# Causal mask of transposed attention scores: mask rows in the contraction and four 32x32 tile products in place of one full product

**Profile.** How to read it: one execution, slowest core, us unless ns; L and a number is a source line. 1 busy time by engine, 2 the same in 40 slices (tenths; PEclk the granted TensorE clock), 3 DMA queues, 4 the chain that set the end, 5 groups by cost and what they waited for, 6 DMA issues and landing times. The chain is left out here.

```text
span 1215.0 us, 19798 instructions
## 1 busy us (share of the span) xinstructions
PE 1064.6 (88%) x6630; PEld 601.1 (49%) x6630; DVE 733.9 (60%) x1542; ACT 595.9 (49%) x1133; POOL 466.4 (38%) x692
## 2 busy tenths in 40 slices
PE   5599999999999995499999925999999974999996
PEld 3244554544455442356655513666666652455554
DVE  2668878778787762733332323777777752466756
ACT  3157667676776663023333304444444304767742
POOL 2444635445464310268788843333333201000000
PEclk9599999999999998599999967999999996999999
DMA  3522424324252202456676651011111022001101
GB/s 133 107 46 28 84 41 82 64 67 96 35 102 54 47 29 85 141 134 139 156 160 131 134 108 44 6 41 40 40 41 40 18 82 77 1 27 44 35 26 44
DMA packets 73684, 85.31 MB, mean 70 GB/s; under 512 B 12576, under 2 KB 67816, under 8 KB 73456
## 3 DMA queue, kind: packets, MB, share of 16 engines
q1 hardware_dynamic: 61296, 67.27, 21.6%
q0 software_dynamic: 12288, 16.79, 8.3%
HBM read 45.58 MB, written 25.47 MB: 58 GB/s over the span
## 5 line engine op out<-in xcount | busy, mean ns | idle before, releaser
L560 DVE TENSOR_REDUCE nmax<-psum 128x1 f32<-128x512 f32 (+3 forms) x352 | 215.4, 636 | 45.4 <-PE psum L779 40.2
L677 ACT ACTIVATE pT<-psum 128x512 f32<-128x512 f32 x320 | 181.1, 596 | 65.6 <-PE psum L800 35.5
L777 PE MATMUL psum<-k6T,q6T 96*128 96x512 bf16 (+3 forms) x512 | 128.3, 310 | 17.7 <-DVE nmax L560 13.8
L797 PE MATMUL psum<-q6T,k6T 99*128 99x512 bf16 x320 | 119.3, 382 | 1.1 <-ACT pT L677 0.9
L1075 POOL DMA_INDIRECT residual<-expert_y,idx_e x64 | 101.1, 1580 | 23.6 <-issue 17.7
L1490 DVE TENSOR_TENSOR l_scores<-psum,const_sb 128x512 f32<-128x512 f32 x128 | 79.4, 682 | 21.0 <-PE psum L1651 21.0
L777 PEld LDWEIGHTS psum<-k6T,q6T 96*128 96x128 bf16 x512 | 45.7, 99 | 91.5 <-DVE nmax L560 59.2
L779 PE MATMUL psum<-negs_bf,ident_bf 128*128 128x128 bf16 (+2 forms) x352 | 88.6, 252 | 0.0
L812 PE MATMUL psum<-pT,v 128*32 128x512 f32 x640 | 85.0, 604 | 0.0
L1062 POOL DMA_INDIRECT expert_tokens<-router_input,idx_e x64 | 63.2, 988 | 53.0 <-POOLq L903 33.8
L1609 PE MATMUL psum<-l_hT,l_w 128*128 128x512 f32 x128 | 63.2, 616 | 0.8 <-ACT l_plus_one L1559 0.8
(11 more groups left out here) (277 smaller groups left out, 2215.4 us busy)
## 6 DMA issues: line engine op xcount, KB each, us to landing
q6T<-q_parts SPq DMA_DIRECT2D x96, 128.0 KB, 4.6
expert_w<-in_ew SPq DMA_DIRECT2D x16, 768.0 KB
x_in<-in_x SPq DMA_DIRECT2D x8, 512.0 KB, 4.2
residual<-x SPq DMA_DIRECT2D x32, 128.0 KB, 1.9
router_input<-h SPq DMA_DIRECT2D x32, 128.0 KB, 1.8
l_x<-residual SPq DMA_DIRECT2D x8, 512.0 KB, 4.0
x_dram<-l_x SPq DMA_DIRECT2D x32, 128.0 KB, 1.7
c_x<-x_dram SPq DMA_DIRECT2D x4, 1024.0 KB, 6.3
```

The lines of the kernel that those rows point to most:

```text
L560: dve.tensor_reduce(nmax[:, i, u * nh:(u + 1) * nh], ps_s[:, n % SR, 0:nh * (i + 1) * P].rearrange("p (h k) -> p h k", h=nh), AX_X, ALU.ma ...
L677: act.activation(pT[:, n % PR].rearrange("p h t -> p (h t)"), ps_t[:, n % TR, :], ACT.Exp, scale=HD ** -0.5).then_inc(probs, 1)
L777: pe.matmul(out[:, a, :], q6T[0:6 * HD, b % 2, u * nh + a, i * P:(i + 1) * P], k6T[0:6 * HD, b % 2, 0:w], start=a == 0, stop=False, skip_g ...
L797: last = pe.matmul(out, k6T[:, b % 2, j * P:(j + 1) * P], q6T[:, b % 2, hg * 4:hg * 4 + 4, i * P:(i + 1) * P], start=True, stop=j < i)
```

**Timings so far.**

| What | Before |
|---|---|
| Median of 3 runs | 1215.72 us (1213.22 to 1218.31) |
| The profiled execution's own time | 1216.87 us |
| Its span in the trace | 1215.0 us |
| TensorE busy with matmuls, whole span | 1064.6 us (88%), 6630 matmuls |
| VectorE / ScalarE / GpSimd busy, whole span | 733.9 / 595.9 / 466.4 us |
| Step ST's first matmul, line 797 | 320 of them, mean 382 ns |
| Its mask matmul, line 800 | 128 of them, mean 380 ns, first at 67.4 us, last at 464.1 us |

**Reference program.**

```python
B, T, C, HEADS, HD = 8, 512, 256, 16, 16
q = (x @ Wq + bq).reshape(Bx, Tx, HEADS, HD)
k = (x @ Wk + bk)[:, :, None, :]
v = (x @ Wv + bv)[:, :, None, :]
q, k = _apply_rope(q, sin, cos, HD), _apply_rope(k, sin, cos, HD)
att = jnp.einsum('bthd,bThd->bhtT', q, k) / math.sqrt(HD)
causal = jnp.triu(jnp.ones((Tx, Tx), bool), 1)
att = jax.nn.softmax(jnp.where(causal, -jnp.inf, att), axis=-1)
out = jnp.einsum('bhtT,bThd->bthd', att, v).reshape(Bx, Tx, Cx)
return out @ Wo + bo
```

**Patch.** The mask table of a diagonal tile is split in two. Blocks of 32 keys by 32 queries that lie wholly above the diagonal get -1e30 from three more contraction rows, which the first matmul takes along (102 rows rather than 99, for j = i alone). The triangles within the four 32x32 blocks on the diagonal get it from four matmuls of 32 contraction rows, 32 output partitions and 4x32 columns, each on its own 32x32 tile of the array. The three rows of `k6T` and `q6T` are written once, at the start: the constants grow by 256 columns, VectorE makes two copies, and one DMA spreads three rows over `q6T`.

```diff
+KROWS = 6 * HD + 6
+    c[6 * HD:6 * HD + 3, C_CAUSAL:C_CAUSAL + P] = 1
+    for r in range(3):
+        c[6 * HD + 3 + r, C_CAUSAL:C_CAUSAL + P] = np.where(i // 32 > r, NEG, 0)
+        c[6 * HD + 3 + r, C_CAUSAL + P:C_CAUSAL + 2 * P] = i // 32 == r
...
-        k6T = sb("k6T", [6 * HD + 3, 2, T], BF16)
+        k6T = sb("k6T", [KROWS, 2, T], BF16)
...
-        q6T = sb("q6T", [6 * HD + 3, 2, H, T], BF16)
+        q6T = sb("q6T", [KROWS, 2, H, T], BF16)
+        crows = sb("causal_rows", [KROWS, P], BF16)
...
                     if s[0] == "rows":
+                        sp.wait_ge(causal_ready, 1)
+                        sp.dma_start(q6T[6 * HD + 3:KROWS].rearrange("p b h (i t) -> p (b h i) t", i=NT),
+                                     crows[6 * HD + 3:KROWS].unsqueeze(1).to_broadcast([3, 2 * H * NT, P])).then_inc(causal_placed, 16)
                         sp.wait_ge(rows_final, 1)
...
                         link(dve.tensor_copy(m.negs_bf[:], m.const[:, C_NEGS:C_NEGS + P]))
+                        at = slice(6 * HD, KROWS)
+                        dve.tensor_copy(crows[at], m.const[at, C_CAUSAL + P:C_CAUSAL + 2 * P]).then_inc(causal_ready, 1)
+                        link(dve.tensor_copy(k6T[at].rearrange("p b (i t) -> p (b i) t", i=NT),
+                                             m.const[at, C_CAUSAL:C_CAUSAL + P].unsqueeze(1).to_broadcast([KROWS - 6 * HD, 2 * NT, P])))
...
-                link(dve.memset(k6T[6 * HD:6 * HD + 3], 1.0))
...
                         out = ps_t[:, n % TR, :].rearrange("p (h t) -> p h t", h=4)
-                        last = pe.matmul(out, k6T[:, b % 2, j * P:(j + 1) * P],
-                                         q6T[:, b % 2, hg * 4:hg * 4 + 4, i * P:(i + 1) * P], start=True, stop=j < i)
+                        if n == 0:
+                            pe.wait_ge(causal_placed, 16)
+                        rows_in = KROWS if j == i else 6 * HD + 3
+                        last = pe.matmul(out, k6T[0:rows_in, b % 2, j * P:(j + 1) * P],
+                                         q6T[0:rows_in, b % 2, hg * 4:hg * 4 + 4, i * P:(i + 1) * P], start=True, stop=j < i,
+                                         skip_group_check=True)
                         if j == i:
-                            last = pe.matmul(out, m.ident_bf[:], m.negt_bf[:].unsqueeze(1).to_broadcast([P, 4, P]),
-                                             start=False, stop=True)
+                            for g in range(4):
+                                at = slice(32 * g, 32 * g + 32)
+                                last = pe.matmul(out[at, :, at], m.ident_bf[at, at],
+                                                 m.negt_bf[at, at].unsqueeze(1).to_broadcast([32, 4, 32]), start=False, stop=True,
+                                                 tile_position=(32 * g, 32 * g), skip_group_check=True)
                         last.then_inc(t_fill, 1)
```

More of the change, by code:

```diff
@@ L37 @@
 C_NEGS = C_ROPE + NT * 2 * HD
-C_NEGT, C_KEEP, C_BD, C_SEQ, C_SGN, C_PARITY, C_HEADS = (C_NEGS + n for n in (128, 256, 384, 512, 513, 514, 516))
+C_NEGT, C_KEEP, C_BD, C_SEQ, C_SGN, C_PARITY, C_CAUSAL, C_HEADS = (C_NEGS + n for n in (128, 256, 384, 512, 513, 514, 516, 772))
 C_SPREAD = C_HEADS + KC * 32
@@ L203, in attention_phase @@
         ready = sem("att_constants_ready")
+        causal_ready = sem("att_causal_rows_ready")
+        causal_placed = sem("att_causal_rows_placed")
         rowb = sb("rowb", [P, 3, 3, C])
```

**Estimate beforehand.** TensorE's order of work was taken to bound the attention phase. A loss of 0.07 us in each of 128 diagonal groups, 9 us, some of it falling into waits, plus 1 us at the start gave 1224 us; range 1207 to 1242.

**Effect.** Change in run time: +0.69%.

The changed kernel takes 1223.89 us (median, 1220.76 to 1225.01) against 1214.82 us for the kernel before on the same chip (1212.09 to 1218.31). The ratio is 1.0069 with a 95% interval of 1.0052 to 1.0087: 8.4 us slower (6.3 to 10.6). The profiled execution took 1223.89 us, its span is 1222.1 us.

What follows compares the result with a forecast made beforehand.

Steps and rivals of the forecast that it cites:

- The way the time moves: Whole kernel: slower, chance 0.60; within 0.5% 0.22; faster 0.18.
- What paces the phase: Middle of the attention phase: TensorE, recorded busy 58.9 of 60 us at full clock, sets the pace by its order of work.
- some of the loss fall into waits: Attention phase: part of the 9 us lost over 128 diagonal groups would be absorbed by waits; no size given.
- The price on entry: Diagonal group, full product to tile products: start spacing 0.31 us rather than 0.22, as for PV, so 0.09 us more.
- Products and the way out: Diagonal group, from the tile products on: 0.05 us of columns side by side, 0.14 us of loads, stagger and exit.
- The removed product: Mask product of 512 columns on the diagonal: worth 0.22 us from start to start, 28 us over 128.
- The loss per group: Each of 128 diagonal groups: 0.28 to 0.29 us instead of 0.22, a loss of 0.07 us, 9 us in all.
- the prediction's dearer case: Diagonal groups: four tiles run one after another, 0.15 us more each, about 1243 us; no chance of its own given.
- The start: Start of the kernel: one added DMA and two copies, an estimated 1 us.

**Why the total came out and two of its terms did not.**

Forecast were 1224 us, measured 1223.89 us. The way the time moves and most of the mechanism were right, but the sum was not right by its terms: one was twice too large, and one was missing. That these two errors nearly cancel is luck.

A group below is one of 128 places: the score product of a diagonal tile with the mask product or products behind it, timed from start to start. PV is the product of probabilities and values, which works in tiles of 32 columns.

**What paces the phase.** The prediction took TensorE's order of work to pace the attention phase. For what a group adds, this held: with the tile products in place sequences follow each other every 53.15 us instead of 52.57, which is 16 groups of 0.036 us. The prediction let some of the loss fall into waits; none of it did. For what a group saves it held only by half: without any tile products each group was 0.26 us shorter, 4.1 us a sequence, and the sequence 2.3 us, because TensorE then waited for GpSimd, VectorE and ScalarE.

**The price on entry.** Forecast were 0.09 us for going from full-array products to tiles, read from PV; measured 0.316 instead of 0.220 us from start to start, 0.095. The tile's weight load starts only with the tile product, while a full product's load runs under the matmul ahead. "Changing tiling mode (not just tile) drains the TensorE", says the Trainium skill, "TensorEngine Tiling (Array Packing)", section Key Properties; the 0.095 us on entry, and the 0.12 us beside the columns behind it, agree.

**Products and the way out, mis-sized.** Forecast were 0.05 us of columns and 0.14 us of loads, stagger and exit, taken from PV's eight fp32 products; measured 0.172 us in all. The removed product was worth 0.233 us, not 0.22: what followed it started after 0.31 us where that was PV (8 of the 128 groups) and after 0.25 us on average where it was another transposed score product (27 groups); behind the tile products these are 0.16 and 0.19 us. The loss per group was forecast at 0.07 us and is 0.036: 4.6 us instead of 9. This term was twice too large.

**Side by side.** The prediction's dearer case, four tiles one after another, did not come about: four more tile products per group cost 0.054 us, the price of 128 columns once.

**The start.** Forecast was 1 us for the added DMA and the two copies; the kernel with this setup and the old mask product is 1.0 us slower (-0.4 to 2.3). With the setup moved out of the way of the loads, the loss stayed at 7.4 us (5.7 to 9.0).

**The missing term.** With tile products in the first of the eight sequences alone the kernel is 5.6 us slower (3.5 to 7.8), where setup (1.0) and 16 groups (0.6) explain 1.6 us. The mean granted clock of its executions is lower, 0.934 against 0.939 for the kernel before on the same chip; for the whole change it is 0.935. In the profiled execution of the whole change the clock came up at 67 rather than 60 us and fell back to half from 74 to 80.5 us, and the first PV product started 5.5 us late. The prediction read the clock in the middle of the phase, where it is at full, and had no term for its rise at the start.

The cause of the 8.4 us, then: the full mask product of 0.23 us was replaced by a group of tile products that needs less of the array but 0.27 us, 0.095 of it to get into the tile form; 128 of them make about 4.6 us, the largest part and shown by the spacing. The setup makes 1.0 us. The rest, nearly 3 us, lies mainly in the first sequence, while TensorE's clock comes up. That it is a matter of the clock is argued and not shown: the mean clock is lower, and in one execution of the kernel with the setup moved back, with the clock at full from 60 us on, the attention phase ended only 4.4 us later than in the kernel before. With tile products in the other seven sequences alone the kernel is 6.3 us slower (4.0 to 8.5), where setup and 112 groups explain 5.0 us, so the share of the first sequence is known to some 2 us only. Why and when the clock is lost there is open: the trace of the whole change shows a late rise and a fall, that of tile products in the first sequence alone only a late rise, which came before any tile product, that without any mask product for the triangles a fall from 70 to 77 us, and those with the setup moved back, with four tile products or eight, neither.

**What to carry to other kernels.**

A small tile product between full-array products is priced from start to start, with the way into and out of the tile form, not by its columns or its busy time: here busy time fell by 18.6 us while the stream grew by about 4.6. A product of a quarter of the columns in tiles lost here against one full-array product of 512 columns where it stood alone. It paid where tile products follow each other: in the eight groups that PV follows, the way from the score product to PV took 0.484 us instead of 0.529, as if one entry served both. And an engine recorded as 98% busy may pass on every delay and yet, as here, only half of a saving.

**What the runs showed that was not expected.**

- Four tiles in four row groups write the same bank of PSUM, on different partitions, at the same time, as far as the spacing tells: 0.054 us for four more products, where one after another would be 4 x 0.054 = 0.22. The Trainium skill, "TensorEngine Tiling (Array Packing)", section Gotcha 1: PSUM Pressure, says that different row tiles cannot access the same bank simultaneously; the trace differs for tiles on the diagonal, and the measurement decides here.
- The granted clock at the start of the attention phase differed from trace to trace, each of another of these kernels: it rose at 60, 61, 62, 67 or 69 us with nearly the same work up to there, and twice it fell back, from 74 to 80.5 us with the tile products and from 70 to 77 us without any mask product for the triangles. In the 4 us ahead of these falls TensorE was recorded busy for 2.90 and 2.43 us; in the kernel before it was busy for 2.80 of the 4 us from 66 to 70 us, and the clock stayed. At half clock there a 512-column product took 0.40 to 0.42 us from start to start instead of 0.22.
- Three more contraction rows (102 instead of 99) hardly changed a matmul's recorded time (386 and 382 ns).
